# Reordering four engines' work in the batch loop of a two-layer transformer with routed experts

## The edit

It reorders instructions and moves some statistics by one batch. On TensorE, layer 0's transposes probs0(2) and probs0(3) go in front of the up product, and the first part of the k product goes behind those of the v products. On VectorE, the first norm's statistics are made for batch i+2 instead of i+1 and behind the maxima top1(0); the copy of probs1T_5 goes in front of layer 0's first reciprocal and division; the copies of probs0T_2 and probs0T_3 and the reciprocal invert1(0) go in front of the proj1 addition. GpSimd's inverse deviation follows the statistics. The last iteration of the rolled loop is unrolled.

```diff
@@ -69,7 +69,7 @@
 USES = ([("scores0_0", 0, 0), ("probs1T_0", 3, 3), ("probs1T_1", 3, 4), ("q1", 2, 5), ("k1", 2, 6), ("probs1T_2", 3, 3), ("probs1T_3", 3, 4)]
         + [("scores0_1", 0, 0), ("probs1T_4", 3, 3), ("probs1T_5", 3, 4), ("x2T", 1, 7), ("x1T", -1, 6), ("att1", 3, 5),
            ("probs0T_0", 0, 3), ("probs0T_1", 0, 4)]
-        + [("scores1_0", 2, 0), ("hid_a", 1, 6), ("hid_b", 1, 7), ("proj1", 3, 5), ("probs0T_2", 0, 3), ("probs0T_3", 0, 4)]
+        + [("scores1_0", 2, 0), ("probs0T_2", 0, 3), ("probs0T_3", 0, 4), ("hid_a", 1, 6), ("hid_b", 1, 7), ("proj1", 3, 5)]
         + [("scores1_1", 2, 0), ("att0", 0, 5), ("ffn", 1, 6), ("proj0", 0, 7), ("x4T", 3, 5)]
         + [("scores1_2", 2, 0), ("q0", -1, 6), ("k0", -1, 7), ("v0", -1, 5), ("v1", 2, 3), ("x3T", 1, 4), ("logits", 3, 6)])
 PLACE = {name: n for n, (name, _, _) in enumerate(USES)}
@@ -341,7 +341,7 @@
 
         if isinstance(i, int):
             return lambda k, by=1: by * i + k
-        value = {(k, 1): eng.snap(i + k) for k in range(-3, 3)}
+        value = {(k, 1): eng.snap(i + k) for k in range(-3, 4)}
         for k in thirds:
             value[k, 3] = eng.snap(3 * i + k)
         return lambda k, by=1: value[k, by]
@@ -534,9 +534,9 @@
 
         for i in range(4):
             body(i)
-        with eng.Fori(4, B - 1) as i:
+        with eng.Fori(4, B - 2) as i:
             body(i)
-        for i in range(B - 1, B + 3):
+        for i in range(B - 2, B + 3):
             body(i)
 
     def place_patches(eng, c):
@@ -627,6 +627,7 @@
                 P.tensor_tensor(rstd[n], var_eps[n], con[0:HT, C_HALF:C_HALF + 2], ALU.pow).then_inc(rstd_made[n], 1)
 
             inv_std(0, 1)
+            inv_std(0, 2)
 
             def over_sum0(u, at):
                 wait(pool, inv0_made[u // 2], at(1))
@@ -640,8 +641,6 @@
 
             def body(i):
                 at = counter(pool, i)
-                if runs(i, -1):
-                    inv_std(0, at(2))
                 if isinstance(i, int) and i == 3:
                     pool.wait_ge(weights_in, 16 * N_WEIGHTS)
                 if runs(i, 3):
@@ -652,6 +651,8 @@
                 if runs(i, 0):
                     over_sum0(1, at)
                     over_sum0(3, at)
+                if runs(i, -2):
+                    inv_std(0, at(3))
                 if isinstance(i, int) and i == B:
                     group_rstd(pool, 0)
                 if runs(i, 2) and not (isinstance(i, int) and i >= B):
@@ -922,6 +923,9 @@
                     have(pe, "q1", at)
                     have(pe, "k1", at)
                     scores1_early()
+                if runs(i, 0):
+                    probs0(2)
+                    probs0(3)
                 if runs(i, 1):
                     have(pe, "x2T", at)
                     a_bank, b_bank = free("hid_a"), free("hid_b")
@@ -935,9 +939,6 @@
                 if runs(i, 3):
                     have(pe, "att1", at)
                     project("proj1", att1, w_proj_s)
-                if runs(i, 0):
-                    probs0(2)
-                    probs0(3)
                 if runs(i, 2):
                     scores1_late(0)
                 if runs(i, 0):
@@ -961,14 +962,16 @@
                     scores1_late(1)
                 if runs(i, -1):
                     have(pe, "x1T", at)
-                    q_bank, k_bank, v_bank = free("q0"), free("k0"), free("v0")
+                    q_bank = free("q0")
                     whole(q_bank, wq_s, 0, x1T, 0, 2)
-                    whole(k_bank, wk_s, 0, x1T, 1, 2)
+                    v_bank = free("v0")
                     whole_v(v_bank, wv_s, 0, x1T, 0)
                 if runs(i, 2):
                     v1_bank = free("v1")
                     whole_v(v1_bank, w_attn_s, 2 * D, x3T, 1)
                 if runs(i, -1):
+                    k_bank = free("k0")
+                    whole(k_bank, wk_s, 0, x1T, 1, 2)
                     for m in range(2):
                         q_op = rest(q_bank, wq_s, 0, x1T, 0, 2, m)
                         k_op = rest(k_bank, wk_s, 0, x1T, 1, 2, m)
@@ -1116,6 +1119,8 @@
 
             dve.wait_ge(full["k0"], 1)
             take_k0(bank[1])
+            norm_stats(0, 1, stats_made[0])
+            norm_var(0, stats_made[0], 1, 2)
 
             def body(i):
                 at = counter(dve, i, (-5, -4, -3, 1, 2, 3))
@@ -1131,9 +1136,6 @@
 
                     dve.wait_ge(h_emb[1], 96)
                     dve.wait_ge(text_in, 48 * len(TEXT_ROWS))
-                if runs(i, -1):
-                    norm_stats(0, i + 1, stats_made[0])
-                    norm_var(0, stats_made[0], at(1), at(2))
                 if runs(i, 0):
                     top0(0, at)
                 if isinstance(i, int) and i == 0:
@@ -1160,10 +1162,11 @@
                     take_probs("probs1T_3", p1T_unit(3), probs_bank("probs1T_3"), at)
                 if runs(i, 0):
                     top0(1, at)
+                if runs(i, 3):
+                    take_probs("probs1T_5", p1T_unit(5), probs_bank("probs1T_5"), at)
+                if runs(i, 0):
                     invert0(0, at)
                     over_sum0(0, at)
-                if runs(i, 3):
-                    take_probs("probs1T_5", p1T_unit(5), probs_bank("probs1T_5"), at)
                 if isinstance(i, int) and i == B:
                     route_end(dve, [bank_of("probs1T_5")], 0, 1, 0, 0)
                     group_apply(dve, 0)
@@ -1172,19 +1175,22 @@
                     over_sum0(2, at)
                 if runs(i, 2):
                     top1(0, at)
-                if runs(i, 3):
-                    wait(dve, proj_bias_added, at(-2))
-                    add_rows("proj1", i - 3, at)
-                    norm_stats(3, i - 3, stats_made[3])
-                    norm_var(3, stats_made[3], at(-2), at(-2))
+                if runs(i, -2):
+                    norm_stats(0, i + 2, stats_made[0])
+                    norm_var(0, stats_made[0], at(2), at(3))
+                if runs(i, 0):
+                    take_probs("probs0T_2", p0T_unit(2), p0_bank("probs0T_2"), at)
+                    take_probs("probs0T_3", p0T_unit(3), p0_bank("probs0T_3"), at)
                 if runs(i, 2):
                     invert1(0, at)
                     if isinstance(i, int) and i >= B:
                         over_sum1(0, at)
                         over_sum1(1, at)
-                if runs(i, 0):
-                    take_probs("probs0T_2", p0T_unit(2), p0_bank("probs0T_2"), at)
-                    take_probs("probs0T_3", p0T_unit(3), p0_bank("probs0T_3"), at)
+                if runs(i, 3):
+                    wait(dve, proj_bias_added, at(-2))
+                    add_rows("proj1", i - 3, at)
+                    norm_stats(3, i - 3, stats_made[3])
+                    norm_var(3, stats_made[3], at(-2), at(-2))
                 if runs(i, 3):
                     norm_apply(3, i - 3, at(-2))
                 if runs(i, 2):
```

More of the change, by code:

```diff
@@ L1174, in body @@
                     top1(0, at)
+                if runs(i, -2):
[4 more added lines that the diff above has]
+                    take_probs("probs0T_3", p0T_unit(3), p0_bank("probs0T_3"), at)
+                if runs(i, 2):
+                    invert1(0, at)
+                    if isinstance(i, int) and i >= B:
+                        over_sum1(0, at)
+                        over_sum1(1, at)
                 if runs(i, 3):
```

## What the kernel has to compute

```python
h = concat(patches @ W.T + b + pos_embed, txt)       # 32 x 164 x 192
h = h + attn0(layernorm(h))     # 6 heads of 32, softmax(q k * scale + lam * anchor_sim), then Wo
h = h + ffn(layernorm(h))       # 192 -> 768, exact gelu, -> 192
h = h + attn1(layernorm(h))     # 12 heads of 16, causal softmax, biases, projection
h = h + moe(layernorm(h))       # 8 experts, top 2, capacity limited, 192 -> 768 relu -> 192
```

## Where the time went without the edit

| | |
|---|---|
| time, median of 3 runs | 1740.63 us (1740.42 to 1742.79) |
| profiled execution, own time | 1739.73 us |
| its span in the profile | 1737.9 us |
| TensorE busy | 1557.3 us (90%) |
| VectorE busy | 873.7 us (50%) |
| ScalarE busy | 878.6 us (51%) |
| GpSimd busy | 774.3 us (45%) |
| mean granted TensorE clock | 0.953 |

### Profiler output for the unedited kernel

One profiled execution on the slowest core, in us unless ns is written; L12 is line 12 of the kernel. 1 busy time (PEld: TensorE's weight loads), 2 busy tenths in 40 slices (PEclk: granted clock), 3 DMA queues, 4 the chain that ended last, 5 costly groups with the idle time before them and its releaser, 6 DMA issues. The chain is left out here.

```text
span 1737.9 us, 39926 instructions
## 1 busy us (share of the span) xinstructions
PE 1557.3 (90%) x14640; PEld 1354.2 (78%) x14640; DVE 873.7 (50%) x2553; ACT 878.6 (51%) x3300; POOL 774.3 (45%) x690
## 2 busy tenths in 40 slices
PE   6789999999999999999999998869889999999990
PEld 6677777777777777777777776658778999999990
DVE  2466776776676676676677677553120221110011
ACT  1367667667667667667767765422222333233320
POOL 0233343333333343343343343333687777787135
PEclk9689999999999999999999998759999999999995
DMA  9960000000000000000000000136232333333221
GB/s 250 294 214 2 1 0 0 0 0 0 0 0 0 0 0 0 0 0 0 0 0 0 0 0 1 45 111 184 68 73 72 91 80 76 80 92 75 59 58 43
DMA packets 101300, 85.61 MB, mean 49 GB/s; under 512 B 33032, under 2 KB 94981, under 8 KB 101252
## 3 DMA queue, kind: packets, MB, share of 16 engines
q1 hardware_dynamic: 60996, 58.11, 11.5%
q0 software_dynamic: 32768, 16.63, 4.6%
q10 hardware_dynamic: 7488, 10.23, 1.9%
HBM read 40.80 MB, written 42.76 MB: 48 GB/s over the span
## 5 line engine op out<-in xcount | busy, mean ns | idle before, releaser
L639 POOL TENSOR_TENSOR arena<-arena 82x492 f32<-82x492 f32 x180 | 178.9, 1007 | 423.2 <-DVE arena L1076 423.2
L1282 ACT ACTIVATE arena<-bank,arena 82x82 f32<-82x82 f32 (+1 forms) x768 | 264.3, 359 | 161.1 <-DVE arena L1066 161.1
L1460 PE MATMUL bank<-arena 128*104 128x192 f32 x1536 | 265.2, 329 | 0.0
L1460 PEld LDWEIGHTS bank<-arena 128*104 128x104 f32 x1536 | 245.3, 170 | 15.8 <-issue 15.8
L1256 ACT ACTIVATE arena<-bank 82x492 f32<-82x492 f32 (+1 forms) x318 | 157.2, 516 | 180.0 <-PE bank L828 103.7
L1440 PE MATMUL bank<-arena 128*128 128x208 f32 (+1 forms) x1536 | 231.7, 351 | 0.0
L1440 PEld LDWEIGHTS bank<-arena 128*128 128x128 f32 (+1 forms) x1536 | 200.6, 191 | 16.3 <-issue 16.1
L1399 POOL DMA_INDIRECT arena<-slots_out,from_slot_g x128 | 187.4, 1464 | 46.2 <-issue 44.3
L528 POOL DMA_INDIRECT slots_in<-arena,to_slot_g x128 | 181.1, 1415 | 49.7 <-issue 47.7
L1504 DVE SCALAR_TENSOR_TENSOR arena<-arena,h 82x192 f32<-82x192 f32 x64 | 22.6, 411 | 307.4 <-DMA arena<-slots_out,from_slot_g 307.4
L627 POOL TENSOR_TENSOR arena<-arena,con 82x2 f32<-82x2 f32 x128 | 89.3, 698 | 161.9 <-DVE arena L1032 159.1
(11 more groups left out here) (120 smaller groups left out, 2548.7 us busy)
## 6 DMA issues: line engine op xcount, KB each, us to landing
slots_in<-arena SPq DMA_DIRECT2D x1, 9984.0 KB, 34.8
slots_out<-arena SPq DMA_DIRECT2D x1, 9984.0 KB, 65.0
arena<-slots_in SPq DMA_DIRECT2D x64, 156.0 KB
slots_out<-arena ACTq DMA_DIRECT2D x64, 156.0 KB
arena<-in_wi SPq DMA_DIRECT2D x16, 384.0 KB, 5.9
arena<-in_wo_moe SPq DMA_DIRECT2D x8, 576.0 KB, 7.7
out<-arena SPq DMA_DIRECT2D x16, 240.0 KB
arena<-in_patchesT SPq DMA_DIRECT2D x2, 1296.0 KB, 10.9
```

The lines of the kernel that those rows point to most:

```text
L639: P.tensor_tensor(rows, rows, inv, ALU.mult).then_inc(p1_made[u], 1)
L1282: op = A(dst[:, hd, :], bank[r][0:HT, n * w:(n + 1) * w], ACT.Exp, bias=nmax1[:, t, hd:hd + 1], accum_out=sum1[:, t, hd:hd + 1])
L1460: op = mm(y_banks[e % 2][0:CT, t * D:(t + 1) * D], hidT[e % 2][:, m, t * CT:(t + 1) * CT], wo_moe_s[e][:, m, :], start=(m == 0), stop=(m = ...
```

## A guess before measuring

TensorE bounds the batch loop; its four repeating waits, 2.14 us a batch, were discounted to about 2.0. Over some 31 batches that is 62 us: 1740.6 - 62 = 1678.6 us, predicted as 1678, range 1660 to 1708.

## Timing with the edit

The edit saved 4.2% of the run time.

The changed kernel takes 1669.18 us (median of 4 runs, 1666.80 to 1669.95) against 1741.71 us of the kernel before in the same runs: a ratio of 0.9581, 95% interval 0.9565 to 0.9598, or 72.5 us less. The profiled execution took 1668.73 us, its span is 1666.7 us.

What follows compares the result with a forecast made beforehand.

Steps and rivals of the forecast that it cites:

- The direction and the cause: Batch loop: TensorE sets the pace, so gain comes only from its own waits; faster by over 0.2% with chance 0.92.
- Transposes and copies: Layer 0's weighting waits for VectorE's copies of the last two transposes; moving both earlier removes 0.95 us a batch.
- Statistics: Second scores wait for ScalarE's exponentials; moving the first norm's statistics starts these earlier, removing 0.38 us a batch.
- Copy of probs1T_5: Layer 1's weighting waits for this VectorE copy; moving it ahead of a reciprocal and a multiplication removes 0.53 us a batch.
- The k product: The q, k and v products wait for VectorE's addition; issuing k, whose bank is freed last, last removes 0.28 us.
- The discount for a new limit: Down product: ScalarE's Gelus, ending at 731.63, nearly hold its new start of 731.73; 2.14 cut to about 2.0 us a batch.
- Nothing behind the loop takes back: After the loop: the 62 us gained over some 31 batches stays whole to the kernel's end.
- The way to the other side: VectorE's statistics before its copies, GpSimd's multiplications gating the up product: new 2.4 us wait a batch, about 1750 us; slower 0.05.

## Review

### Why the prediction was right, and where it missed

**The direction and the cause held.** The forecast was 1678 us within 1660 to 1708 us; it took 1669.18 us. The cause: in the loop TensorE sets the pace, and its order and VectorE's left it waiting in every batch. The change removes these waits without adding work, and a batch shrinks from 32.91 to 30.37 us. Put back one at a time, the parts lengthen the batch by 1.10 us (layer 0's last transposes and their copies), 0.85 us (the first norm's statistics), 0.58 us (the copy of probs1T_5) and 0.00 us (the k product): 2.53 of the 2.54 us. The waits add up; they did not hide one another. The batch gained 0.54 us more than the 2.0 forecast, and the kernel 72.5 us and not 62.

**Transposes and copies, forecast at 0.95 us a batch: 1.10.** With both back the kernel took 1695.17 us, layer 0's weighting waited exactly 0.95 us, and the logits product came 0.18 us later through ScalarE's chain. Both halves are needed. With the transposes alone back it took 1700.90 us: the copies came in time, but the proj1 addition, now behind them, kept the bank that the weighting writes, and TensorE waited 0.39 us for it. With the copies alone back it took 1763.63 us, 1.3% slower than before the change: there the earlier transposes only delay proj1, the copies stand behind proj1's addition, and the weighting waited 1.80 us.

**Statistics, forecast at 0.38 us: 0.85. This term of the sum was mis-sized.** The forecast counted only the wait of the second scores. The same lateness of VectorE also held the last transposes of layer 1, which wait for a bank between their halves. In the kernel before this stood under TensorE's weight loads, not under its matmuls (the waits, 200 to 1000 us):

```profile
PEld bank L828 <- DVE arena L1090: 7.6, 24, 0.3
```

7.6 / 24 = 0.32 us a batch. With the statistics alone put back the kernel took 1691.68 us, and this wait was there again (8.0 us over 25 batches): the second scores started 0.54 us later behind the down product and the operation behind the transposes 0.84 us later. The two waits make 0.70 us; the other 0.15 us stands in no row of the waits.

**Copy of probs1T_5, forecast at 0.53 us: 0.58.** With it alone put back the kernel took 1685.05 us.

**The k product, forecast at 0.28 us: nothing. This step failed.** The forecast took a wait that it saw in the rows for one that is worth its length. With the first part of the k product put back in front of the v products the kernel took 1669.79 us. TensorE passes the q product 0.27 us earlier and gives it back some 4.5 us later at the logits product, which must wait for ScalarE's copy of q0. That copy comes behind ScalarE's exponentials, and these behind VectorE's additions and maxima, which the k order does not move: the logits product starts 11.13 us behind the down product with the new k order and 11.14 us with the old one. That the forecast came near has luck in it: this term was 0.28 us too high, the statistics 0.47 us too low.

**The discount for a new limit, from 2.14 to about 2.0 us, was right in kind; the limit cost some 0.06 us.** The forecast feared that the Gelus would hold the down product, and they do, barely. It starts 0.15 us behind their end (530.26 and 530.41), and 1.32 us behind the start of layer 0's weighting. In the kernel before, and with the transposes and copies put back, the Gelus ended some 1.05 us ahead of the down product, and it started 1.26 us behind the weighting. ScalarE makes two table loads a batch, 1.28 us each in every trace here; the one ahead of the Gelus is part of this chain, the one behind them ends before VectorE's maxima release the next exponentials. The Trainium skill, ScalarE: Activation LUTs, section "What ACT_TABLE_LOAD costs", gives about 1283 ns for a load, with which this agrees, and another 1380 ns of draining for each switch, which the trace does not show: in the changed kernel the last operation of the exponentials ends at 527.12, the load stands from 527.13 to 528.41 and the Gelu starts at 528.43. By an estimate from that section's total of 2.66 us a switch, the Gelus would end, and the down product start, some 1.4 us later; the measurement decides.

**"Nothing behind the loop takes back" missed a loss of some 2.6 us in the last iterations.** From the first down product to the last the profiled span shrank from 1027.1 to 953.0 us, by 74.1; from there to the end it grew from 632.3 to 636.4. TensorE's timeline at two transposes of x4 behind the last down product, before, after, and with layer 0's transposes and copies put back:

```profile
1112.62 0.81 PE L701 MATMUL bank<-con,arena 82*128 82x82 f32 x4 [0.90 <-DVE arena L1038]
...
1131.52 0.81 PE L701 MATMUL bank<-con,arena 82*128 82x82 f32 x4 [0.17 <-DVE arena L1038]
```

```profile
1035.89 0.81 PE L702 MATMUL bank<-con,arena 82*128 82x82 f32 x4 [2.30 <-DVE arena L1041]
...
1057.42 0.81 PE L702 MATMUL bank<-con,arena 82*128 82x82 f32 x4 [2.68 <-DVE arena L1041]
```

```profile
1064.15 0.81 PE L702 MATMUL bank<-con,arena 82*128 82x82 f32 x4 [2.30 <-DVE arena L1041]
...
1083.18 0.81 PE L702 MATMUL bank<-con,arena 82*128 82x82 f32 x4 [0.17 <-DVE arena L1041]
```

From one to the other it takes 18.90 us before and 21.53 after. In the iterations from i = B on, VectorE makes two of layer 1's divisions itself, right behind the reciprocal that the change puts in front of the proj1 addition; so the fourth norm, which makes x4, comes later. With the proj1 addition back in front of the reciprocal the same stretch takes 19.03 us and the wait is 0.17 again. The longer first wait is no loss: these transposes start 9.38 us behind the start of the last down product instead of 10.80. From that start to the last logits product the two make 1.2 us together (55.3 and 56.6). The other 2.9 us lie behind the last logits product, where the program is the same, and the profiled executions of the eight kernels differ as much there, from 580.4 to 584.6 us; no cause is shown for them.

**The way to the other side did not come.** The forecast named a new wait of 2.4 us a batch, through the statistics in front of the copies and GpSimd's multiplications, at about 1750 us; the copies end 2.77 us ahead of the weighting. A kernel slower than the one before came only with the copies of layer 0's last transposes alone put back, and for another reason: these copies stood behind the proj1 addition, TensorE waited 1.80 us for them, the clock fell behind most of these waits, and the kernel took 1763.63 us.

What stays open: the parts put back one at a time cost 26.0 + 22.5 + 15.9 + 0.6 = 65.0 us, 7.5 less than the 72.5 of the whole. The loop does not hold the difference: from the first down product to the last they cost 29.5 + 25.4 + 18.0 + 0.0 = 72.9 of the 74.1 us. It lies ahead of the first down product (75.1 to 80.0 us in these traces) and behind the last (632.3 to 636.4), with one profiled execution each, and was not traced further. The unrolling of one more iteration was in every one of these kernels, so no run shows what it does.

### What to carry to other kernels

Where one engine sets the pace and each of its waits ends on a chain that is late by itself, add the waits, and look under its weight loads too: 0.32 of the 0.85 us that the statistics cost stood only there. Before counting a wait as gain, follow the engine to its next meeting with the other engines; if that start is set by a chain that the change does not move, the wait only moves. Where a producer is moved forward on one engine, move its consumer on the other as well: either half alone lost 32 to 94 us of the gain here, more than the 26 us that leaving out both cost. And ask who else shares the bank: with the copies moved but not the transposes, TensorE waited not for the copies but for the addition behind them, which had yet to free the bank.

### What the runs showed of the hardware

A wait costs more than its length where the clock falls behind it. With the copies of layer 0's last transposes alone put back, TensorE waited 1.80 us in each of the 24 batches from 200 to 1000 us. Behind 20 of these waits the down product took 4.89 to 5.81 us, with the same 24 matmuls (in one such batch the granted clock was 0.70 to 0.79 over the next 7 us); behind the other four it took 4.13 us, as in the kernel before. The Trainium skill, TensorE: Matmul & The Clock Gate, section "What's actually happening", says that the clock is set by how busy the engine has lately been and has the two levels 1.2 and 2.4 GHz; the traces agree so far as the clock stood at 1.00 from 200 to 1000 us in the changed kernel, which hardly waits, and at 0.96 with the copies alone back. A wait as long as 1.80 us is not required: with these transposes alone put back, waits of 0.39 and 0.56 us were followed in some batches by a clock of 0.71 and a batch of 32.94 us instead of 31.26, while in the kernel before, with waits up to 0.95 us, it stood at 1.00 from 210 to 1000 us. Which waits tip it stays open.
